# Causal attention re-cut from pieces of one PSUM bank per head into units of 4 heads x 128 queries with whole score rows, and fp32r transposes in every stage

### Which function is being tuned?

```python
q = _apply_rope(q, sin, cos, half)
k = _apply_rope(k, sin, cos, half)
qg = q.reshape(b, t, HKV, GROUP, DH)
att = jnp.einsum('bthgd,bshd->bhgts', qg, k) / np.float32(np.sqrt(DH))
causal = jnp.tril(jnp.ones((t, t), dtype=bool))
att = jnp.where(causal[None, None, None, :, :], att, -jnp.inf)
att = jax.nn.softmax(att, axis=-1)
y = jnp.einsum('bhgts,bshd->bthgd', att, v).reshape(b, t, d)
```

### Which lines change?

The unit of attention is now 4 heads x 128 queries (16 units in a turn of two groups). A score row is computed whole, up to 1024 columns in two adjacent PSUM banks, so it has one maximum, one exponential and one sum, and nothing is joined; one reciprocal serves two rows. A job is now 128 keys x 4 heads x 128 queries, always 512 columns wide. The score ring has 2 places of two banks, the transpose ring 3 banks. The order of the steps on each engine is sorted from planned times in a table, and every turn starts in the midst of the one before. Keys are doubled by four DMAs instead of POOL, queries are loaded by tiles of 128, and y is stored in rows of 128 columns. In all stages, transposes that read float32 data with a float32 identity now read the same bytes as fp32r with an fp32r identity.

```diff
@@ -188,6 +192,8 @@
         w_lo = sb("w_qkv_lo", [P, KD, W], F32R)
         cos_sb = sb("cos_sb", [P, NT, HALF])
         sin_sb = sb("sin_sb", [P, NT, HALF])
+        with nc.sbuf_tensor("x_words", [P, X_RING, D], F32R) as x_words:
+            x_words = x_words[:]
         x_in = sb("x_in", [P, X_RING, D])
         xT_hi = sb("xT_hi", [P, 2, KD, P], F32R)
         xT_lo = sb("xT_lo", [P, 2, KD, P], F32R)
...
@@ -301,7 +309,8 @@
                     after(pe, xT_lo_ready, of_batch(b, 2 * NT, 2 * t + h - 1))
                     for i in range(KD // 2):
                         k = h * (KD // 2) + i
-                        last = nc.tensor.transpose(ps_x[h][:, i * P:(i + 1) * P], x_in[:, t % X_RING, k * P:(k + 1) * P], K.ident[:])
+                        last = nc.tensor.transpose(ps_x[h][:, i * P:(i + 1) * P].bitcast(F32R), x_words[:, t % X_RING, k * P:(k + 1) * P],
+                                                   K.ident_r[:])
                     last.then_inc(x_transposed, 1)
...
+class AttentionPlan:
+    GROUPS = 2
+    TILES = (7, 0, 6, 1, 5, 2, 4, 3)
+    SETTLE = 26.0
+    V_LAG = 15.0
+    RINGS = 3
+
+    def __init__(self):
+        self.units = [(gi, tt) for gi in range(self.GROUPS) for tt in self.TILES]
+        self.UNITS = len(self.units)
+        self.ROWS = self.UNITS * GROUP
+        self.jobs = [(v, j) for v, (_, tt) in enumerate(self.units) for j in range(tt + 1)]
+        self.JOBS = len(self.jobs)
+        self.first_job = [self.jobs.index((v, 0)) for v in range(self.UNITS)]
+        self.last_job = [self.jobs.index((v, tt)) for v, (_, tt) in enumerate(self.units)]
+        self.KITEMS = self.GROUPS * 4
+
...
+        row_cost = lambda tt: 2.0 * (1 + tt // CHUNK) + 0.5
+        job_cost = 2.0 + 4 * 0.3
+        rows_total = sum(GROUP * row_cost(tt) for _, tt in self.units)
+        self.period = rows_total + self.JOBS * job_cost
+        share = self.period / rows_total
+        starts, at = [], 0.0
+        for _, tt in self.units:
+            starts.append(at)
+            at += GROUP * row_cost(tt) * share
+        starts.append(at)
+        row_at = [starts[n // GROUP] + n % GROUP * row_cost(self.units[n // GROUP][1]) * share for n in range(self.ROWS)]
+        step = self.period / self.JOBS
+        first = max(starts[v + 1] + self.SETTLE - self.first_job[v] * step for v in range(self.UNITS))
+        job_at = [first + k * step for k in range(self.JOBS)]
+        per_group = self.UNITS // self.GROUPS
+        q_at = [starts[v] - 14.0 for v in range(self.UNITS)]
+        k_at = [starts[m // 4 * per_group] - (60.0, 50.0, 40.0, 30.0)[m % 4] for m in range(self.KITEMS)]
+        earlier = lambda times, n, back: times[n - back] if n >= back else times[n - back + len(times)] - self.period
+
...
+        rows = lambda kind, after: [(row_at[n] + after, kind, n) for n in range(self.ROWS)]
+        jobs = lambda kind, after: [(job_at[k] + after, kind, k) for k in range(self.JOBS)]
+        ends = lambda kind, after: [(job_at[self.last_job[v]] + after, kind, v) for v in range(self.UNITS)]
+        queries = lambda kind, after: [(q_at[v] + after, kind, v) for v in range(self.UNITS)]
+        keys = lambda kind, after: [(k_at[m] + after, kind, m) for m in range(self.KITEMS)]
+        pairs = lambda kind, after: [(row_at[2 * m + 1] + after, kind, m) for m in range(self.ROWS // 2)]
+        plans = {
+            "PE": rows("scores", 0.0) + jobs("transpose", 0.1) + jobs("multiply", self.V_LAG) + queries("queries", 0.0)
+                  + keys("keys", 0.05),
+            "DVE": rows("maximum", 4.0) + jobs("low", 4.0) + pairs("reciprocal", 14.0) + keys("keys", 2.0),
+            "ACT": rows("exponential", 9.0) + jobs("high", 1.5) + ends("y", self.V_LAG + 3.0) + queries("queries", 1.5),
+            "POOL": rows("scale", 20.0) + ends("add_y", self.V_LAG + 20.0),
+            "SP": [(earlier(q_at, v, per_group) + 3.0, "load_q", v) for v in range(self.UNITS)]
+                  + [(earlier(k_at, 4 * gi + 3, 4) + 3.0, "load_k", gi) for gi in range(self.GROUPS)]
+                  + [(job_at[self.last_job[gi * per_group + per_group - 1]] - self.period + self.V_LAG + 4.0, "load_v", gi)
+                     for gi in range(self.GROUPS)]
+                  + ends("move_y", self.V_LAG + 6.0) + ends("store_y", self.V_LAG + 30.0)
+                  + [(q_at[self.UNITS - 1] + 5.0, "load_next", 0)],
+        }
+        shift = -min(at for plan in plans.values() for at, _, _ in plan)
...
-        S_RING, T_RING, Y_RING = 3, 4, 4
+        S_RING, Q_RING, PT, Y_RING = 2, 4, 8, 4
+        PROBS = JOBS // GROUPS
...
+        with nc.sbuf_tensor("prob_words", [P, PROBS, GROUP, P], F32R) as prob_words:
+            prob_words = prob_words[:]
+        prob = sb("prob", [P, PROBS, GROUP, P])
...
+        ps_s = [bank(f"ps_s{i}", 2) for i in range(S_RING)]
+        ps_t = [bank(f"ps_t{i}") for i in range(plan.RINGS)]
...
+        def width(n):
+            return (plan.units[n // GROUP][1] + 1) * P
+
+        def probabilities(of, n):
+            v, h = n // GROUP, n % GROUP
+            slot = plan.first_job[v] % PROBS
+            return of[:, slot:slot + plan.units[v][1] + 1, h, :]
+
+        def tiles(of, n):
+            return of.rearrange("p (j k) -> p j k", k=P)
+
...
-            def scores(g, n):
-                parity, c, i, first, width = piece(n)
-                tt = CHUNK * c + i
-                group = n % NS // SLOT // GROUP
-                if n % SLOT == 0:
-                    after(pe, q_ready, count(g, NQ, items_before(n + SLOT, is_query)))
-                    after(pe, k_ready, count(g, NK, items_before(n + SLOT, is_key)))
-                after(pe, exp_done, count(g, NS, n + 1 - S_RING))
+            def wait_bank(it, kind, n):
+                user = plan.bank_user_before(it.g, kind, n, NG)
+                if user:
+                    before, k, turn = user
+                    if before == "queries":
+                        turn.wait(pe, q_ready, UNITS, k)
+                    elif before == "keys":
+                        turn.wait(pe, k_ready, KITEMS, k)
+                    else:
+                        turn.wait(pe, pT_lo_ready, JOBS, k)
+
+            def scores(it, n):
+                v, h = n // GROUP, n % GROUP
+                gi, tt = plan.units[v]
+                if h == 0:
+                    it.wait(pe, q_ready, UNITS, v)
+                    if v % PER_GROUP == 0:
+                        it.wait(pe, k_ready, KITEMS, 4 * gi + 3)
+                it.wait(pe, exp_done, ROWS, n - S_RING)
                 out = ps_s[n % S_RING]
-                wide = max(width, 2 * P)
-                diagonal = first + width == P * (tt + 1)
-                for part in range(2):
-                    last = nc.tensor.matmul(out[:, 0:wide], qT[:, parity, tt * P:(tt + 1) * P],
-                                            kT[:, group, part, first:first + wide],
-                                            start=(part == 0), stop=(part == 1 and not diagonal))
-                if diagonal:
-
-                    last = nc.tensor.matmul(out[:, width - P:width], K.ident_h[:], K.mask[:], start=False, stop=True)
-                last.then_inc(s_done, 1)
-
-            def transpose_qk(g, n):
-                part, half = item(n)
-                group = n // SLOT // GROUP
-                at = item_place(n)
-                if part is None:
-                    wait_loaded(pe, g, group, staging.q_loaded)
+                banks = 1 + tt // CHUNK
+                for m in range(banks):
+                    first = m * BANK
+                    wide = max(min(width(n) - first, BANK), 2 * P)
+                    for part in range(2):
+                        nc.tensor.matmul(out[:, first:first + wide], qT[:, v % Q_RING, h, :], kT[:, gi, part, first:first + wide],
+                                         start=(part == 0), stop=(part == 1 and m < banks - 1))
+                nc.tensor.matmul(out[:, width(n) - P:width(n)], K.ident_h[:], K.mask[:], start=False, stop=True)\
+                    .then_inc(s_done, 1)
+
+            def transpose_queries(it, v):
+                gi, tt = plan.units[v]
+                it.wait(pe, q_loaded[tt], GROUPS, gi, 16)
+                wait_bank(it, "queries", v)
+                for h in range(GROUP):
+                    last = nc.tensor.transpose(ps_t[plan.bank("queries", v)][:, h * P:(h + 1) * P].bitcast(F32R),
+                                               q_sb[:, tt, h].rearrange("p e d -> p (e d)"), K.ident_r[:])
+                last.then_inc(q_transposed, 1)
+
+            def transpose_keys(it, m):
+                gi, part, half = m // 4, m % 2, m // 2 % 2
+                it.wait(pe, k_loaded, GROUPS, gi, 64)
+                wait_bank(it, "keys", m)
+                for i in range(CHUNK):
+                    last = nc.tensor.transpose(ps_t[plan.bank("keys", m)][:, i * P:(i + 1) * P].bitcast(F32R),
```

(208 more changed lines are left out.)

373 lines of the change are left out of this document (110 added, 263 removed).

### Where does the old version spend its time?

How to read it: one execution, slowest core, us unless ns; L and a number is a source line. 1 busy time by engine, 2 the same in 40 slices (tenths; PEclk the granted TensorE clock), 3 DMA queues, 4 the chain that set the end, 5 groups by cost and what they waited for, 6 DMA issues and landing times. The chain is left out here.

```text
span 2695.5 us, 46754 instructions
## 1 busy us (share of the span) xinstructions
PE 2545.9 (94%) x14153; PEld 2070.4 (77%) x14153; DVE 1795.3 (67%) x3409; ACT 1317.1 (49%) x3163; POOL 993.6 (37%) x1362
## 2 busy tenths in 40 slices
PE   8999999979999999999999989999989999999797
PEld 6888888868877788878787867888867878787543
DVE  4333333359998889999898977644455556565698
ACT  3111111139888888889888972100132222231298
POOL 1222222226665566656566652111110101010297
PEclk9999999989999999999999999999999999999899
DMA  5333334332322222333222325543321222212265
GB/s 183 127 121 118 116 121 164 117 125 69 90 82 81 81 79 81 97 99 89 80 83 82 89 60 189 178 160 128 124 86 63 75 83 75 82 62 79 102 222 207
DMA packets 126746, 293.04 MB, mean 109 GB/s; under 512 B 10288, under 2 KB 34096, under 8 KB 126512
## 3 DMA queue, kind: packets, MB, share of 16 engines
q1 hardware_dynamic: 126512, 290.23, 32.2%
HBM read 155.98 MB, written 117.44 MB: 101 GB/s over the span
## 5 line engine op out<-in xcount | busy, mean ns | idle before, releaser
L956 POOL TENSOR_SCALAR prob<-prob,factor 128x512 f32<-128x512 f32 (+3 forms) x768 | 435.8, 587 | 393.5 <-DVE factor L902 393.5
L736 PE MATMUL ps_s<-kT,qT 128*128 128x512 f32 (+2 forms) x1536 | 475.1, 391 | 34.4 <-ACT prob L830 23.3
L830 ACT ACTIVATE prob<-ps_s,neg_max 128x512 f32<-128x512 f32 (+3 forms) x768 | 462.8, 603 | 57.8 <-DVE neg_max L878 57.4
L878 DVE TENSOR_REDUCE neg_max<-ps_s 128x1 f32<-128x512 f32 (+3 forms) x768 | 423.0, 551 | 101.2 <-PE ps_s L741 65.7
L777 PE MATMUL ps_t<-ident,prob 128*128 128x128 f32 x2304 | 384.9, 276 | 9.0 <-DVE pT_lo L913 7.5
L913 DVE TENSOR_TENSOR pT_lo<-ps_t,pT_hi 128x512 fp32r<-128x512 f32 (+2 forms) x640 | 383.5, 600 | 6.3 <-ACT pT_hi L843 5.7
L843 ACT ACTIVATE pT_hi<-ps_t 128x512 fp32r<-128x512 f32 (+2 forms) x640 | 352.9, 552 | 50.6 <-PE ps_t L777 48.5
L777 PEld LDWEIGHTS ps_t<-ident,prob 128*128 128x128 f32 x2304 | 278.0, 141 | 41.4 <-DVE pT_lo L913 9.0
L792 PE MATMUL ps_o<-pT_hi,v_sb 128*128 128x512 f32 (+2 forms) x640 | 262.1, 409 | 9.6 <-ACT y_both L849 9.6
L736 PEld LDWEIGHTS ps_s<-kT,qT 128*128 128x128 f32 x1536 | 238.4, 196 | 40.6 <-ACT prob L830 26.9
L364 ACT ACTIVATE split<-rot 128x1536 fp32r<-128x1536 f32 x32 | 47.7, 1490 | 447.1 <-POOL rot L457 447.1
(11 more groups left out here) (186 smaller groups left out, 4889.7 us busy)
## 6 DMA issues: line engine op xcount, KB each, us to landing
qkv<-split SPq DMA_DIRECT2D x32, 1536.0 KB, 6.3
qk_sb<-qkv SPq DMA_DIRECT2D x15, 2560.0 KB, 11.1
x_in<-x SPq DMA_DIRECT2D x64, 512.0 KB, 3.4
x_in<-in_x SPq DMA_DIRECT2D x32, 512.0 KB, 6.9
y_low<-y_both SPq DMA_DIRECT2D x128, 128.0 KB, 2.7
yT<-y_sb SPq DMA_DIRECT2D x128, 128.0 KB, 2.3
x_res<-in_x SPq DMA_DIRECT2D x32, 512.0 KB, 3.6
x<-x_res SPq DMA_DIRECT2D x32, 512.0 KB, 2.6
```

The source lines that it names most:

```text
L736: last = nc.tensor.matmul(out[:, 0:wide], qT[:, parity, tt * P:(tt + 1) * P], kT[:, group, part, first:first + wide], start=(part == 0), s ...
L830: nc.scalar.activation(prob[c][:, parity, i, first:first + width], ps_s[n % S_RING][:, 0:width], ACT.Exp, bias=neg_max[:, parity, p:p + 1] ...
L878: nc.vector.tensor_reduce(neg_max[:, parity, p:p + 1], ps_s[n % S_RING][:, 0:width], axis=AX.X, op=ALU.max, negate=True).then_inc(max_read ...
L956: nc.gpsimd.tensor_scalar(row, row, factor[:, parity, p:p + 1], 1.0, ALU.mult, ALU.mult).then_inc(p_normed, 1)
```

### How fast was the old version?

| | before |
|---|---|
| time, median of 3 (lowest to highest) | 2698.51 us (2696.64 to 2699.53) |
| the profiled execution's own time; its span | 2697.3 us; 2695.5 us |
| PE busy (share of the span) | 2545.9 us (94%) |
| DVE busy | 1795.3 us (67%) |
| ACT busy | 1317.1 us (49%) |
| POOL busy | 993.6 us (37%) |
| 128x128 transposes of `prob` by PE | 2304 |

### What happened to the run time?

The edit cost 1.0% of the run time.

The changed kernel takes 2725.77 us (median of 4 runs, 2725.57 to 2731.1) against 2699.02 us for the one before: ratio 1.0104, interval 1.009 to 1.0118, so 1% slower. The profiled execution spans 2724.0 us against 2695.5.

The account below looks back on a forecast made before the run. Attention was taken as bound by PE only just ahead of DVE and ACT, cross-attention by PE alone. 2698 us less 105 in attention and 36 elsewhere gave about 2557 us, 8 times in 10 between 2490 and 2635.

Parts of the forecast that it names:

- the wait for places costs 20 us: Attention: two score places instead of three, each held longer by a long row, give back 20 us of the saving.
- the places as the way to a slower kernel: Attention: 1 us of queueing per row's chain, two rows in flight; attention 1075 us, kernel near 2720 us; slower had chance 0.08.
- fp32r saves 48 ns on each of 2304 transposes, 110 us: Attention, PE: transposes of probabilities fall from 167 to 119 ns each as fp32r, 110 us less.
- PE loses 125 us: Attention, PE: 110 us less from transposes and 15 us less from V products and scores, of 1015 us.
- DVE as forecast, ACT less: Attention: DVE 110 to 130 us less (fewer reductions, no joining); ACT some 115 us less before overlap (fewer exponentials, accumulator reads).
- 36 us less outside attention: Other stages bound by PE: some 900 transposes turn fp32r and save 40 ns each, 36 us.

### Why was the prediction wrong?

**Main cause.** The change made attention 35.7 us longer (1034.4 to 1070.1 us), although all engines lost work, because whole score rows leave room for only two of them in PSUM where three pieces had fitted. Each row holds its place for 3.5 us on average, and the fixed orders of PE and ACT wait for each other through those two places: PE stood 84.9 us for exponentials instead of 23.3, and per head it was idle 1.86 us instead of 0.88. With four places for the rows of up to 512 columns, and nothing else changed, the kernel took 2640.4 us instead of 2725.8 and that wait was 8.0 us. Taking one of three places from the kernel before cost it 138 us.

**The step "the wait for places costs 20 us" was mis-sized, by a factor of three.** PE's wait for exponentials grew by 61.6 us. Had only this term been wrong, the sum would still have come out faster: it took 125 us off for PE's work, added 20 for the places and took 36 off elsewhere, 141 us less in all. Measured were 29 us less of PE's busy time, 63 us more idle time of PE and 7 us less elsewhere, which makes 27 us more. The largest miss is that of PE's work (96 us), then the places (43) and the other stages (29). In the kernel itself it is the places that turn the sign, as four of them alone brought it 58 us below the kernel before.

I had named the places as the way to a slower kernel, at about 2720 us with a head at 16.8 us and 1 us of queueing in every row's chain of scores, maximum and exponential, and gave it 8%. The path was right: a head took 16.51 us, and a row waited 0.33 us for its maximum and 0.75 for its exponential. That the total came so near is partly luck: it had attention 60 us longer and the rest 36 us shorter, where 36 longer and 7 shorter were measured. And the waits are no fixed addition to the chain: with the maximum taken over 128 columns only, 0.47 us less in each row, the kernel took just 14 us less, as the exponential then waited longer for its turn on ACT.

**The step "fp32r saves 48 ns on each of 2304 transposes, 110 us" was wrong by more than half.** The figure came from dividing a group's busy time, a union of overlapping matmuls, by its count. In the order of starts in the kernel before, it took 0.91 us from the first of four float32 transposes past the two score matmuls behind them, and 0.84 us with fp32r: 18 ns a transpose, about 40 us in all. In the changed kernel the same group takes 0.89 us (median of 16), which is only 5 ns a transpose. The matmul behind the transposes starts 28 ns after the last float32 one and 82 ns after the last fp32r one, which takes part of the gain back. In the changed kernel, transposes of the probabilities follow each other at 85 ns (median of the starts) against 109 ns before. The Trainium skill, page "TensorE: Matmul & The Clock Gate", section "Back-to-back issue gap", states about 81 ns per matmul of 128 columns for a stream of weight loads and matmuls, set by both; the trace's 85 ns is near it, the 109 ns of float32 transposes is not.

**The step "PE loses 125 us" therefore failed too.** PE's busy time per head fell from 15.11 to 14.65 us, 64 x 0.46 = 29 us. Against that stood 64 x 0.98 = 63 us more idle time; the difference, 34 us, is the result in attention. Busy time isn't work alone: with four places for short rows the same work was busy 14.28 us a head, 53 us less than before over 64 heads, and that is still under half of 125. With the transposes alone changed, the kernel before took 2687.9 us, 10 us less, and its turns of 8 heads stayed at 127 to 129 us, though PE had less to do and idled more (1.07 us a head instead of 0.88). So PE's work alone didn't set the pace of attention even before, though PE was busy 95% of it. (In that run PE was at half clock, 1.2 of 2.4 GHz, for 102 us of attention instead of 58; turns with 3 us and with 10 us of half clock took equally long in the kernel before, so the clock is an unlikely reason.)

**DVE as forecast, ACT less.** In 760 to 1560 us DVE was busy 718.87 us for 50.25 heads (603 accumulator reads, 12 a head) and then 612.01 us for 48.6 (389, 8 a head): 14.31 to 12.59 us a head, 110 us over 64 heads, the forecast's lower end. ACT went from 696.95 to 635.17 us, 13.87 to 13.07 a head, 51 us and not some 115; part of what I counted overlapped: the sum of ACT's groups fell from 18.8 to 15.4 us a head, their union by 0.8. Neither bound the stage afterwards (DVE 75%, ACT 78% busy in 1000 to 1300 us).

**The step "36 us less outside attention" failed.** The projections became some 7 us shorter. The three stages behind attention took 1083.1 us before and after, and 1080.8 us with the transposes alone. At 18 ns each, the 640 transposes of cross-attention should have given 12 us. The traces show what stands against them: the granted clock in cross-attention fell from 0.99 (1982 to 2526 us of the kernel before) to 0.95 (2009 to 2554 us of the one after), and to 0.94 with the transposes alone. PE stood at half clock for 15 us of this stretch before and for 59 after; during or right behind the transposes of the attention matrix the clock fell three times for 3.4 us before, and four times for 6.8 to 13.7 us after. 54 matmuls instead of 20 started 427 ns behind the last one, and not 227, which alone is 7 us. By an estimate from these figures the clock took back between 7 and (59 - 15) / 2 = 22 us, against the 12 that the transposes should have given; no run separates the two.

**Range and chances.** 2725.8 us lies outside 2490 to 2635, and a 90% chance of faster was far too high: three engines at 88 to 95% busy, tied by a ring with fewer places, can be slower with less work.

### What carries over to other kernels?

When a change makes the items of a ring larger and their number smaller, set the time that a place is held, divided by the number of places, beside the busy time of each engine. The work alone gives no warning: 2.42 us a row is 2.42 / 2 x 8 rows = 9.7 us a head, and a head took 16.5. The waits in the fixed orders were another 1.08 us a row, and they come from a trace and not from a sum, so a change in the number of places is best run by itself first. If small items share the ring with large ones, give them small places; that alone was worth 85 us here. Look at the granted clock of every stage before a saving on PE is booked, as it can take the saving back. And price a PE operation by the distance of starts across the operation and what follows it, not by busy time over count.

### What did the runs show of the hardware that I had not expected?

The distances of starts below are medians at full clock, worked out from the traces. Four float32 transposes of 128x128 start 109 ns apart; the score matmul behind them starts 28 ns after the last one, and then the next one 315 ns later, where two score matmuls without transposes ahead of them start 231 ns apart (changed kernel). With fp32r in the changed kernel the transposes start 85 ns apart, the first of two V products 86 ns behind the last of them, and the second 303 ns later, instead of 227 without transposes ahead. So the cost of a transpose on PE shows partly in the spacing of the next matmul, and the group's own rows can't price it.

The second is the clock: with fp32r transposes in place of float32 ones and nothing else changed, PE stood at half clock for 102 us of attention instead of 58, and for 63 us instead of 15 of cross-attention. Its whole span was granted 0.96 instead of 0.98.
